# A graph layer on one core: weights, zeros and basis maps reordered in the stage before the sweep

### What does this kernel compute?

```python
h = relu(layernorm(x))                                   # per node
basis = outer(hat(attr[:, 0]), hat(attr[:, 1]))          # 3 x 3 linear hats of the edge's two attributes
messages = einsum('ek,ei,kio->eo', basis, h[src], weight)    # weight: 9 x 32 x 32
out = zeros(N, 32).at[dst].add(messages)
out = out / maximum(degree(dst), 1)[:, None]
return x + out + h @ root_w.T + root_b
```

### Which lines change?

It acts on the head. The four loads of `w_c` are issued right behind those of `dst_r`, ahead of `src_r`; the broadcast load of `bias` goes behind the maps. The tiles of zeros and `w_bd` are filled by GpSimd instead of VectorE. The DMA that clears `agg` is in two parts (6 and 5 rows of 1024 columns instead of one part of 10); ScalarE issues the first once the destinations and the weights have landed, and the second behind its hats. The hats come behind that wait on ScalarE. ScalarE takes a square root before its first copy, and its cuts of `agg` are smaller. The pieces in which the maps are written are of 8, 40 and 50 groups instead of 32, 64 and 2. SyncE waits before the sweep for `tables_up` instead of `idx_made` and `weights_placed`.

```diff
--- before.py
+++ after.py
@@ -120,7 +120,7 @@
         bias_parts = sb("bias_parts", [3, CC], BF16)
         xg_early = sb("xg_early", [P, EARLY, GT * C])
 
-        MAP_PIECES = ((0, 32), (32, 96), (96, GRP))
+        MAP_PIECES = ((0, 8), (8, 48), (48, GRP))
         consts_made = sem("consts_made")
         pool_consts = sem("pool_consts")
         rows_padded = sem("rows_padded")
@@ -143,6 +143,7 @@
         bias_all_in = sem("bias_all_in")
         step_done = sem("step_done")
         zeros_made = sem("zeros_made")
+        w_bd_zero = sem("w_bd_zero")
         agg_zero = sem("agg_zero")
         agg_zero_in = sem("agg_zero_in")
         tables_up = sem("tables_up")
@@ -152,7 +153,7 @@
         root_turned = sem("root_turned")
         early_in = [sem(f"early_in{g}") for g in range(EARLY)]
 
-        CONSTS = 6 + 8 + 2 + 1
+        CONSTS = 5 + 8 + 2 + 1
         TABLE_STEPS = 7
 
         def gather(rows, idx, landed):
@@ -175,7 +176,7 @@
             pl_f = tmp("pl_f", [GRP, GT, P])
             maps_r = tmp("maps_r", [GRP, GT, MAPS, P])
 
-            ZERO_ROW, ZERO_ROWS = 1024, 10
+            ZERO_ROW, ZERO_ROWS = 1024, 11
             zeros = tmp("zeros", [P, ZERO_ROW])
             w_c = tmp("w_c", [P, K, C])
             iota_i = tmp("iota_i", [P, P], I32)
@@ -208,10 +209,11 @@
             is_wide = tmp("is_wide", [1, 1])
             is_early = tmp("is_early", [1, 1])
             again = tmp("again", [1, 1])
+            rooted = tmp("rooted", [P, 1])
             sweeps_f = tmp("sweeps_f", [1, 1])
             DMA_END = ZERO_ROW * ZERO_ROWS
-            ACT_CUTS = (DMA_END, DMA_END + 3000, DMA_END + 6800, DMA_END + 14200)
-            DVE_CUTS = (DMA_END + 14200, AGG_COLS)
+            ACT_CUTS = (DMA_END, DMA_END + 2600, DMA_END + 5800, DMA_END + 13200)
+            DVE_CUTS = (DMA_END + 13200, AGG_COLS)
             def turned(table):
                 return table[:].rearrange("g q (e t) -> g q t e", t=GT)
 
@@ -234,12 +236,11 @@
 
                 sp.wait_ge(rows_padded, 1)
                 load_rows(dst_r[:].rearrange("g q p -> g (q p)"), dst, dst_in)
+                for q in range(4):
+                    sp.dma_start(w_c[q * C:(q + 1) * C, :, :], weight.rearrange("k i o -> i k o")).then_inc(weights_in, 16)
                 sp.wait_ge(rows_padded, 3)
                 load_rows(src_r[:], src, idx_rows_in)
                 sp.dma_start(bias_r[:], root_b.rearrange("(a c) -> a c", a=1).broadcast_to([3, C])).then_inc(bias_in, 16)
-                sp.dma_start(bias[:], root_b.rearrange("(a c) -> a c", a=1).broadcast_to([P, C])).then_inc(bias_all_in, 16)
-                for q in range(4):
-                    sp.dma_start(w_c[q * C:(q + 1) * C, :, :], weight.rearrange("k i o -> i k o")).then_inc(weights_in, 16)
                 sp.wait_ge(consts_made, 3)
                 for b in range(4):
                     sp.dma_start(root_bd[b * C:(b + 1) * C, b * C:(b + 1) * C], root_w).then_inc(root_in, 16)
@@ -247,10 +248,10 @@
                 for n, (g0, g1) in enumerate(MAP_PIECES):
                     sp.dma_start(maps_dram[g0:g1, :, :, :].rearrange("g q m p -> g (q m p)"),
                                  maps_r[g0:g1, :, :, :].rearrange("g q m p -> g (q m p)")).then_inc(maps_out[n], 16)
+                sp.dma_start(bias[:], root_b.rearrange("(a c) -> a c", a=1).broadcast_to([P, C])).then_inc(bias_all_in, 16)
                 sp.wait_ge(sweeps_made, 1)
 
-                sp.wait_ge(idx_made, 1)
-                sp.wait_ge(weights_placed, 4)
+                sp.wait_ge(tables_up, 3)
 
             def make_hats(act):
                 act.dma_start(src_idx[:, 0:EARLY * GT].rearrange("p (g t) -> p g t", t=GT),
@@ -263,15 +264,23 @@
                               ).then_inc(attr_in, 16)
                 act.dma_start(attr_r[full_groups:GRP, 0:tail_edges * D],
                               edge_attr[full_groups * EG:E, :].rearrange("(g e) d -> g (e d)", g=1)).then_inc(attr_in, 16)
-                act.wait_ge(zeros_made, 1)
-                act.dma_start(agg[:, 0:DMA_END].rearrange("p (n z) -> p n z", n=ZERO_ROWS),
-                              zeros[:].unsqueeze(1).broadcast_to([P, ZERO_ROWS, ZERO_ROW])).then_inc(agg_zero_in, 16)
+                def clear_rows(n0, n1):
+                    act.dma_start(agg[:, n0 * ZERO_ROW:n1 * ZERO_ROW].rearrange("p (n z) -> p n z", n=n1 - n0),
+                                  zeros[:].unsqueeze(1).broadcast_to([P, n1 - n0, ZERO_ROW])).then_inc(agg_zero_in, 16)
+
                 act.wait_ge(consts_made, 1)
+
+                nc.scalar.activation(rooted[:], zero[:], ACT.Sqrt)
 
                 def clear(n):
                     cols = slice(ACT_CUTS[n], ACT_CUTS[n + 1])
                     nc.scalar.copy(agg[:, cols], zero[:].broadcast_to([P, cols.stop - cols.start])).then_inc(agg_zero, 1)
                 clear(0)
+
+                act.wait_ge(dst_in, 3 * 16)
+                act.wait_ge(weights_in, 4 * 16)
+                act.wait_ge(zeros_made, 1)
+                clear_rows(0, 6)
                 act.wait_ge(attr_clipped, 1)
                 one_attr = attr_c[:].rearrange("g (q e t d) -> g q t e d", q=GT, t=GT, d=D)
                 for d in range(D):
@@ -281,9 +290,10 @@
                                 maps_r[:, q, 2 * d + n, :].rearrange("g (t e) -> g t e", t=GT), one_attr[:, q, :, :, d],
                                 ACT.Relu, bias=-sign, scale=2 * sign)
                         last.then_inc(hats_made, 1)
+                clear_rows(6, ZERO_ROWS)
                 clear(1)
                 act.wait_ge(weights_done, 2)
-                act.wait_ge(consts_made, 6)
+                act.wait_ge(w_bd_zero, 1)
                 for q in range(4):
                     rows = slice(q * C, (q + 1) * C)
                     nc.scalar.copy(w_bd[rows, :, rows], w_c[rows, :, :]).then_inc(weights_placed, 1)
@@ -293,6 +303,8 @@
             def gather_early(pool):
                 nc.gpsimd.iota(iota_i[:], pattern=[[1, P]], base=0, channel_multiplier=0).then_inc(pool_consts, 1)
                 nc.gpsimd.iota(col_i[:], pattern=[[1, 1]], base=0, channel_multiplier=1).then_inc(pool_consts, 1)
+                nc.gpsimd.memset(zeros[:], 0.0).then_inc(zeros_made, 1)
+                nc.gpsimd.memset(w_bd[:], 0.0).then_inc(w_bd_zero, 1)
                 pool.wait_ge(idx_in, 16)
                 for g in range(EARLY):
                     for t in range(GT):
@@ -312,11 +324,9 @@
                 nc.vector.memset(dst_r[pad, :, :], PAD_NODE).then_inc(rows_padded, 1)
                 nc.vector.memset(attr_r[pad, :], 0).then_inc(rows_padded, 1)
                 nc.vector.memset(src_r[pad, :], 0).then_inc(rows_padded, 1)
-                nc.vector.memset(zeros[:], 0.0).then_inc(zeros_made, 1)
                 for cleared in (zero, quarter, root_bd, center):
                     nc.vector.memset(cleared[:], 0.0).then_inc(consts_made, 1)
                 nc.vector.memset(eps[:], EPS).then_inc(consts_made, 1)
-                nc.vector.memset(w_bd[:], 0.0).then_inc(consts_made, 1)
                 dve.wait_ge(consts_made, 4)
                 for b in range(4):
                     rows = slice(b * C, (b + 1) * C)
@@ -625,7 +635,7 @@
 
                                 for n in range(len(MAP_PIECES)):
                                     sp.wait_ge(maps_out[n], 16)
-                                sp.wait_ge(agg_zero_in, 16)
+                                sp.wait_ge(agg_zero_in, 2 * 16)
                             sp.dma_start(node_view(c), blocks_view(x, c)).then_inc(x_in[slot], 16)
                             if c == LAST:
                                 sp.dma_start(node_tail(), x[full_blocks * P:N, :]).then_inc(x_in[slot], 16)
@@ -719,7 +729,7 @@
                         def add_window(g, t, start):
                             win = win_of(g)
                             if g == 0 and t == 0:
-                                dve.wait_ge(agg_zero_in, 16)
+                                dve.wait_ge(agg_zero_in, 2 * 16)
                                 dve.wait_ge(agg_zero, 4)
 
                             dve.wait_ge(S["win_made"], g * GT + t // 2 * 2 + 2)
```

### What did one profiled run look like?

One profiled execution on the slowest core, in us unless ns is written; L12 is line 12 of the kernel. 1 busy time (PEld: TensorE's weight loads), 2 busy tenths in 40 slices (PEclk: granted clock), 3 DMA queues, 4 the chain that ended last, 5 costly groups with the idle time before them and its releaser, 6 DMA issues. The chain is left out here.

```text
span 598.7 us, 14549 instructions
## 1 busy us (share of the span) xinstructions
PE 521.6 (87%) x4114; PEld 454.0 (76%) x4114; DVE 483.7 (81%) x1356; ACT 360.2 (60%) x1104; POOL 412.1 (69%) x429
## 2 busy tenths in 40 slices
PE   0229999999999999999999999998899989999870
PEld 0118998999899888988888887887777777887760
DVE  8355766687778878888888998988898989999974
ACT  6276676777666667666666666555555555555520
POOL 6777677777777777777777777777777666650042
PEclk9999999999999999999999999999999999999985
DMA  8979776689687978887789799788968677977343
GB/s 237 286 143 187 159 148 144 134 166 166 125 162 159 161 151 159 175 162 161 153 153 177 148 177 156 145 162 159 168 129 175 139 153 149 163 144 144 64 64 57
DMA packets 237157, 92.24 MB, mean 154 GB/s; under 512 B 216590, under 2 KB 222864, under 8 KB 236980
## 3 DMA queue, kind: packets, MB, share of 16 engines
q1 hardware_dynamic: 222338, 79.20, 66.8%
q0 software_dynamic: 12544, 6.45, 7.8%
q10 hardware_dynamic: 2196, 5.66, 3.2%
HBM read 71.60 MB, written 14.41 MB: 144 GB/s over the span
## 5 line engine op out<-in xcount | busy, mean ns | idle before, releaser
L159 POOL DMA_INDIRECT xg<-in_x_dram,src_idx x368 | 348.2, 946 | 122.8 <-issue 104.9
L965 PE MATMUL bank<-w_bd,spread 128*128 128x128 f32 x1764 | 219.8, 279 | 21.0 <-DVE placed L707 20.6
L965 PEld LDWEIGHTS bank<-w_bd,spread 128*128 128x128 f32 x1764 | 205.5, 192 | 30.5 <-DVE placed L707 30.1
L729 DVE TENSOR_TENSOR agg<-agg,bank 128x99 f32 (+4 forms) x392 | 114.2, 291 | 47.4 <-DVE agg L729 13.2
L695 DVE SCALAR_TENSOR_TENSOR spread<-bank,maps 128x1024 f32<-128x1024 f32 x98 | 119.5, 1219 | 18.6 <-ACT spread L866 10.8
L977 PE MATMUL bank<-placed,onehot 128*128 128x198 f32 (+4 forms) x784 | 124.6, 300 | 3.1 <-DVE agg L729 2.2
L889 ACT ACTIVATE onehot<-iota_row,minus_plane 128x128 f32<-128x128 f32 x392 | 126.4, 409 | 0.0
L977 PEld LDWEIGHTS bank<-placed,onehot 128*128 128x128 f32 x784 | 107.1, 192 | 6.3 <-DVE agg L729 3.2
L861 ACT ACTIVATE sq<-bank 128x128 f32<-128x128 f32 x98 | 27.2, 277 | 103.5 <-PE bank L947 103.5
L707 DVE TENSOR_TENSOR placed<-scaled,bank 128x384 f32<-128x384 f32 (+4 forms) x98 | 65.7, 671 | 1.0 <-PE bank L965 0.9
L894 ACT ACTIVATE onehot<-onehot 128x512 f32<-128x512 f32 x98 | 61.6, 629 | 0.0
(11 more groups left out here) (119 smaller groups left out, 565.9 us busy)
## 6 DMA issues: line engine op xcount, KB each, us to landing
maps<-basis_maps SPq DMA_DIRECT2D x392, 128.0 KB
node<-in_x_dram SPq DMA_DIRECT2D x48, 256.0 KB, 5.6
out_dram<-node SPq DMA_DIRECT2D x48, 256.0 KB, 3.5
xg<-in_x_dram,src_idx POOLq DMA_INDIRECT x368
agg<-zeros ACTq DMA_DIRECT2D x1, 5120.0 KB, 24.1
basis_maps<-maps_r SPq DMA_DIRECT2D x1, 1024.0 KB, 14.9
basis_maps<-maps_r SPq DMA_DIRECT2D x1, 512.0 KB, 14.1
attr_r<-in_edge_attr_dram ACTq DMA_DIRECT2D x1, 384.0 KB
```

Source lines behind the costliest of these rows:

```text
L159: return nc.gpsimd.indirect_dma_start(out=rows, out_offset=None, in_=x, in_offset=bass.IndirectOffsetOnAxis(idx, 0)).then_inc(landed, 16)
L729: nc.vector.tensor_tensor(a, a, ps_win[t][:, 0:win * CW], ALU.add).then_inc(S["win_added"], 1)
L965: last = nc.tensor.matmul(ps_msg[:, 0:GT * C], spread[g % 2][:, n, :], w_bd[:, k, :], start=(n == 0), stop=(n == K - 1))
```

### What were the times without the change?

| | |
|---|---|
| time, median of 3 (us) | 598.97 (598.43 to 599.72) |
| the profiled execution (us) | 600.35, its span 598.7 |
| TensorE busy | 521.6 us, 87% of the span |
| VectorE busy | 483.7 us, 81% |
| GpSimd busy | 412.1 us, 69% |
| ScalarE busy | 360.2 us, 60% |
| mean granted TensorE clock | 0.984 |
| DMA packets | 92.24 MB, mean 154 GB/s |

### What happened to the run time?

Run time went up by 1.5%.

| | before | after |
|---|---|---|
| time, median (us) | 598.93 | 607.92 (606.75 to 608.81) |
| ratio, 95% interval | | 1.0147 (1.0130 to 1.0165) |
| the profiled execution, its span (us) | 600.35, 598.7 | 606.75, 605.1 |
| first spread of the sweep starts (us) | 39.74 | 45.43 |

The change makes the kernel 9.0 us slower. The profiled execution of after is the fastest of its four and that of before slower than all its timed runs, so the two traces differ by 6.4 us only. Read the traces for where the time goes, and the medians for how much.

The account below looks back on a forecast made before the run. TensorE paces the sweep; in the head VectorE's chain waits for weights. Engines alone gain 9 us, the DMA takes part back, leaving 39.74 - 33.5, about 6: 593.0 us, range 589.5 to 596.8.

Parts of the forecast that it names:

- The engines' share: Head: weights at about 10 us let VectorE's chain go on at 19 to 20 instead of 28.1; first spread possible near 31.
- the request: Head, SyncE: first maps asked for at about 25 to 26 us instead of 34.99, after the last indices.
- Two smaller terms: Head DMA: the clear starts about 6 us later; the maps are written 1 to 2 us later, as hats wait for weights.
- The step that failed: Head: first maps, loading beside the clear and behind 1.5 MB of maps on the same queue, land at about 33.5 us.
- The late clear: Head DMA: the clear, 24.1 us long before, starts about 6 us later, is 10% longer; DMA takes back part of 9 us.
- The gain that I counted: Head: first spread near 31 instead of 39.74 by engines alone, a gain of 9; with the DMA about 6 us.
- A slowing that I did name: Head: shared DMA with the later clear brings first maps and nodes only at 39 to 40 us: 599.5 us; slower 0.03.
- The carrying on: Sweep: TensorE sets the pace, busy 20.00 of 20.00 us, so what the head saves reaches the end undiminished.
- almost nothing but the head changes: Sweep: beyond what the head saves, almost no change in the rest of the kernel.
- The table loads: Entry to the sweep: the square root's table up front takes two loads of 1.28 us off the first step.

### Why was the prediction wrong?

**The main cause.** I forecast 593.0 us, 6 faster, and it came to 607.9, 9 slower. Once the weights come early, the 16 DMA engines bound this head, and not the chain on the compute engines. The change takes 10 us out of the chain (VectorE goes on at 18.1 us instead of 28.1) and nothing out of the DMA work; it adds 0.5 MB of zeros to the DMA that clears the sums (the clear), puts it later, in the way of the first maps, and loads the DMA engines unevenly. With the pieces of before put back the kernel took 603.47 us; with 2.62 MB of the zeros moved from the DMA to ScalarE as well it took 594.85, 4.4 us less than before. Those 2.62 MB are 8.8 to 9.0 us at the 291 to 297 GB/s that the DMA moved in that stretch, and 8.6 were won.

**The engines' share was right, the request in part by luck.** I said that with the weights early VectorE's chain would go on at 19 to 20 us, the maps be asked for at 25 to 26 and the first spread be possible near 31. Measured: 18.1, 26.8, and rectified rows at 28.2. But I let the request wait for the last indices, and these were done at 24.0; it waited for the write of the first maps to device memory, which ended at 26.75. With the pieces of before it went out at 28.3, and with the zeros early too at 29.8, each time within 0.1 us of the end of that write. Two smaller terms were off: the clear started 4.0 us later and not 6, and the maps' write was issued at 16.75, no later than before (16.79).

**The step that failed** was the landing of the first maps, "at about 33.5": they came at 45.4. By the first spread's start in the traces, 3.9 of those 12 us go when the old pieces are put back (41.5), 2.3 more when the clear is early again as well (39.2), and 5.7 stay:
- *Uneven pieces, missed altogether.* The forecast says nothing of the pieces of 8, 40 and 50 groups in place of 32, 64 and 2. But pieces of 40 and 50 rows ran on 10 DMA engines and those of 32 and 64 on 16, by their completions. Six engines were through with the zeros at 31 us and ten kept on to 38.8 to 45.1, with the first maps behind. Giving the old pieces back took the kernel from 607.92 to 603.47 us, and the new pieces alone in the kernel before cost 3.3 us (602.64 against 599.38). Even counts are not all of it: with pieces of 16, 80 and 2 groups, all on 16 engines but the last, the kernel took 605.14 us, 1.7 more than with 32, 64 and 2, and why is open.
- *The late clear, right in kind and too small in size.* I said that it takes "part of it back". With the clear early and in one part again, the kernel took 604.29 in place of 607.92 us with the uneven pieces, and 600.00 in place of 603.47 with the even ones: about 3.5 us each time.
- *The gain that I counted was not there.* That is the rest, told next.

**Why early weights gained nothing.** With the old pieces of the maps and the early clear in one part both put back, the kernel with its early weights took 600.00 us, ratio to before 1.0005 (0.9989 to 1.0020). I took the 9.87 us in which VectorE waited for the weights, its longest wait in the head, for the head's bound. The DMA share of 1.02 and 0.95 between 10 and 30 us was in my own rows, and I used it for a correction only. What counts is how long the DMA had been idle before the first maps: with a share of 0.27 between 30 and 35 us, that was about 3.6 us in the kernel before. So, by this estimate, 3.6 us was about the most that an earlier request could bring with the same bytes, and 0.5 MB more of zeros at 300 GB/s takes 1.7 of it; the rest went where some DMA engines ended the zeros 10 us after others (27.2 and 37.3 us), which was not followed further. (The 3.6 and 1.7 are worked out from the rows; no run took the 0.5 MB away by itself, nor moved the weights alone in the kernel before.) A slowing that I did name, the clear in the way of maps and nodes, I put at 599.5 us, and all that is slower at 3 in 100.

**The carrying on was right in the main.** A shift of the first spread goes through the sweep: 5.7 us at the first group are 6.2 at the last. But "almost nothing but the head changes" leaves something out. In all six profiled kernels with the other edits of the change, the spread is 0.2 to 0.35 us later against before at the same groups (the 37th, 46th and 60th, for three), and between the third group and the last they lose 0.6 to 0.9 us; with half the zeros moved it was 2.1: 7.6 us were won at the start and 5.5 left. The kernel before with the new pieces alone has none of these steps and loses 0.25. So some part of the change costs about half a microsecond in the sweep, whatever the head does; which one was not followed. The table loads did leave the first step, as I said: the kernel after has one load of 1.28 us, at 3.75 us, and the kernel before has one at 4.95 and two more on entry to the sweep, at 37.26 and here:

```profile
39.02 1.28 ACT L873 ACT_TABLE_LOAD   x1
```

What that is worth by itself was not tried.

### What carries over to other kernels?

When the DMA engines are full through a stage, a long wait for one small load may show only its place in the queue: here it was brought forward, and the wait moved to another load. Count the bytes up to the point that matters, divide by the measured rate, and take the idle time of the DMA as the most that can be won, unless bytes go elsewhere (here 3.6 us, and nothing came of it); then look for those that are needed late and move them off, to an idle engine or behind. When a DMA is cut into pieces, check by the completions on how many engines each ran: here 40 and 50 rows ran on 10, 32, 64 and 80 on 16. That is needed and not enough, since even pieces of 16 and 80 were still 1.7 us slower than of 32 and 64. And when a request comes out at the forecast time, look what released it all the same.

### What did the runs show of the hardware?

Two queues of different issuers shared the DMA engines one for one by packets, though the packets of one were 32 times as large. The DMA queues of the kernel before between 10 and 20 us (packets, MB, share of 16 engines; q10 is ScalarE's with the clear, q1 SyncE's with the weights and the root weights):

```profile
q10 hardware_dynamic: 710, 2.91, 93.5%
q1 hardware_dynamic: 710, 0.09, 5.7%
```

The same number of packets, one kind of 4 KB and the other nearly all of 128 B; in each 2 us of that stretch the two counts differ by 2 at most. So the 0.15 MB of weights, in 1152 packets, took until 28.1 us; in the kernel after, issued before the clear, they landed by 8.2. For the clear that company is nearly free (5.7% of the engines), and the load of small packets moved at the pace of the large ones. It is no general rule: with the old pieces, between 22 and 25 us, SyncE's queue moved 29 packets of 16 KB beside 72 of ScalarE's. The Trainium skill says in "DMA: Bandwidth & Descriptors", section "Issuing engines are not separate DMA queues", that DMAs of all issuers end on the same 16 engines and interleave; this trace agrees and shows the ratio.

In every profiled kernel TensorE entered the sweep, after a head in which it was nearly idle, at the lower of its two levels, 1.2 GHz. The durations show it: the same two products of 128 x 512 in the kernel before, first in its entry to the sweep and then 11 us later,

```profile
43.38 2.07 PE L993 MATMUL bank<-nxt,center 128*128 128x512 f32 x2 [0.68 <-ACT nxt L901]
...
54.38 1.12 PE L993 MATMUL bank<-nxt,center 128*128 128x512 f32 x2
```

and 2.08 us in the kernel after, at 49.33. In the kernel before the change came in the middle of its first eighteen products of w_bd: one took 418 ns up to 47.2 us, and 275 from 47.7 on. The clock column does not show this: it says 1.00 up to there in seven of the eight traces, where the record of the clock begins only at 39 to 53 us. With the old pieces alone the record begins at 18.1 us, and there it says 0.50 from 21.5 to 48.8. There the same two products took 2.07 us at 45.64. So the mean clock of 0.963 in that trace, against 0.984 to 0.987 in the others, is a difference of the record and explains no time, and a clock of 1.00 in a window of a nearly idle stage needs a check against a duration.
